# Layer 0's routed feed-forward: row lists from products of a place's low and high digits, made two experts ahead, with zeroes and two experts' weights loaded in the attention before

### What does this kernel compute?

```python
    x_flat = x.reshape(n, c)                      # 4096 rows, normalised
    scores = (x_flat @ Wg.T).T                    # 8 experts
    top_vals, token_idx = jax.lax.top_k(scores, capacity)      # capacity 512
    token_w = jax.nn.softmax(top_vals, axis=-1)
    xg = x_flat[token_idx]
    h = jax.nn.silu(jnp.einsum('eic,ehc->eih', xg, W1)) * jnp.einsum('eic,ehc->eih', xg, W3)
    y = jnp.einsum('eih,ech->eic', h, W2) * token_w[..., None]
    out = jnp.zeros_like(x_flat).at[token_idx.reshape(-1)].add(y.reshape(-1, c))
```

### Which lines change?

- The six weight loads of experts 0 and 1 and the zeroes for the last layer's buffer (in six pieces of two transfers, from a tile of zeroes that POOL sets) are issued by SP within attention's timetable. SP waits for the zeroes before barrier 1.
- The maximum of each expert and its spread over partitions are computed within rounds 0 to 3 of the search.
- A place is split in a high digit (which of four blocks of 128) and a low digit (0 to 127). The list of an expert is a product of a 128x128 one-hot tile of the low digit, as weights, with 20 columns: the block's five columns multiplied by the one-hot of the high digit. The result stands in the orientation that is needed, so that the copy of five rows and the turning go.
- The lists of experts 0 and 1 are made first; the list of e + 2 is prepared on VectorE within the hidden products of e, in four parts, and multiplied by TensorE after the down products of e. Four list buffers instead of two.
- TensorE turns the rows of expert e + 1 between the hidden and the down products of e. POOL runs gathers 0 and 1, then scatter e and gather e + 2.

```diff
+        ev += [(8 * i + 20, 1, "empty", (i,)) for i in range(6)] + [(8 * i + 72, 1, "ahead", (i,)) for i in range(2)]
...
+        def empty(i):
+            sp.wait_ge(sig("a_zero"), 1)
+            for d in c.xs_d:
+                rows = d.rearrange("(j p) c -> p j c", p=128)
+                n = rows.shape[1]
+                lo, hi = n * i // 6, n * (i + 1) // 6
+                sp.e.dma_start(rows[:, lo:hi, :], self.ZT.rearrange("p (a n) -> p a n", a=1)
+                               .broadcast_to([128, hi - lo, D])).then_inc(sig("a_xs"), 16)
...
-        walk(self.order, {"load_x": load_x, "fetch": fetch})
+        walk(self.order, {"load_x": load_x, "fetch": fetch, "empty": empty, "ahead": lambda e: experts.load_expert(sp, e)})
+        sp.wait_ge(sig("a_xs"), 16 * 12)
...
+        g.e.memset(self.ZT, 0.0).then_inc(sig("a_zero"), 1)
...
+    def load_expert(self, sp, e):
+        c, sig = self.c, self.c.sig
+        if e >= 2:
+            sp.wait_ge(sig("f_dnp"), 2 * (e - 2) + 2)
+        for dst, src in zip(self.FW[e % 2], ("F1T", "F3T", "F2T")):
+            sp.e.dma_start(dst, c.a[src][e].rearrange("(k p) n -> p k n", p=128)).then_inc(sig(f"f_w{e % 2}"), 16)
...
-        load_expert(0)
-        load_expert(1)
...
+        gather(1)
         for e in range(8):
-            if e + 1 < 8:
-                gather(e + 1)
             scatter(e)
+            if e + 2 < 8:
+                gather(e + 2)
...
+        gathered(0)
+        for e in range(8):
             for hc in range(4):
                 s.wait_ge(sig("f_hT"), 4 * e + hc - 1)
                 s.wait_ge(sig("f_upp"), 8 * e + 2 * hc + 1)
                 s.e.activation(self.SH[hc % 2], self.hidden_bank(e, 2 + 2 * hc), ACT.Silu).then_inc(sig("f_sh"), 1)
+            if e + 1 < 8:
+                gathered(e + 1)
...
+            if n == 0:
+                p.wait_ge(sig("f_mx"), 1)
+                tr(ps[0:1, 3, 0:128], sm[:, 8:9], c.idf[:]).then_inc(sig("f_mxp"), 1)
+            if n == 2:
+                p.wait_ge(sig("f_mx"), 2)
+                mm(ps[:, 3, 128:129], self.row[0:1, :], c.onf[0:1, 0:1], start=True, stop=True).then_inc(sig("f_mxp"), 1)
...
         def indices(e):
-            bank = ps[:, e % 2, :]
-            p.wait_ge(sig("f_r5"), e - 1)
+            bank = ps[:, e % 2, 0:20]
+            p.wait_ge(sig("f_ix"), e - 1)
+            p.wait_ge(sig("f_mv"), e + 1)
             for t in range(NT):
-                p.wait_ge(sig("f_oh"), NT * e + t + 1)
-                mm(bank[0:5, :], self.cols[:, t, e, 0:5], self.OH[t % 4], start=(t == 0),
-                   stop=(t == NT - 1)).then_inc(sig("f_ohp"), 1)
-            p.wait_ge(sig("f_ix"), e)
-            p.wait_ge(sig("f_r5"), e + 1)
-            for i in range(4):
-                k = tr(ps[:, 7, 8 * i:8 * i + 5], self.R5[e % 2][0:5, 128 * i:128 * i + 128], c.idf[0:5, 0:5])
-            k.then_inc(sig("f_ixp"), 1)
+                p.wait_ge(sig("f_oh"), 4 * e + t // 8 + 1)
+                i = mm(bank, self.OH[e % 2][:, t, :], self.MV[e % 2][:, t, :, :], start=(t == 0), stop=(t == NT - 1))
+            i.then_inc(sig("f_ixp"), 1)
...
         indices(0)
+        indices(1)
+        gathered(0)
         for e in range(8):
+            hidden(e)
             if e + 1 < 8:
-                indices(e + 1)
-            products(e)
+                gathered(e + 1)
+            down(e)
+            if e + 2 < 8:
+                indices(e + 2)
...
+            if n == 0:
+                v.e.tensor_reduce(sm[:, 8:9], S2, AX.X, ALU.max).then_inc(sig("f_mx"), 1)
+            if n == 1:
+                v.wait_ge(sig("f_mxp"), 1)
+                done(v.e.tensor_reduce(sm[0:1, 16:24], ps[0:1, 3, 0:128].rearrange("p (e b) -> p e b", b=16), AX.X, ALU.max,
+                                       negate=True))
+                v.e.tensor_copy(self.row[0:1, :].rearrange("p (e b) -> p e b", b=16),
+                                sm[0:1, 16:24].rearrange("p (e b) -> p e b", b=1)
+                                .broadcast_to([1, 8, 16])).then_inc(sig("f_mx"), 1)
+            if n == 3:
+                v.wait_ge(sig("f_mxp"), 2)
+                v.e.tensor_copy(sm[:, 9:10], ps[:, 3, 128:129]).then_inc(sig("f_neg"), 1)
             take()
...
+        POS, WT = GT, U
+        give(ts(POS, RK, -1.0, None, ALU.add))
         v.wait_ge(sig("f_ex"), 1)
-        give(v.e.scalar_tensor_tensor(out=J1, in0=U, scalar=1.0, in1=SEL, op0=ALU.mult, op1=ALU.mult,
+        give(v.e.scalar_tensor_tensor(out=J1, in0=self.EX, scalar=1.0, in1=SEL, op0=ALU.mult, op1=ALU.mult,
                                       accum_out=sm[:, 10:11]))
         take()
-        WT = U
+        done(v.e.tensor_copy(pos.rearrange("p e h b -> p h e b"),
+                             ps[:, 2, 0:256].rearrange("p (h e b) -> p h e b", h=2, e=8)))
+        take()
         done(v.e.reciprocal(sm[:, 11:12], ps[:, 1, 0:1]))
         give(ts(WT, J1, sm[:, 11:12], None, ALU.mult))
+        at, hi, lo = pos.rearrange("p e h b -> p (e h b)"), *(k.rearrange("p e t -> p (e t)") for k in (self.hi, self.lo))
+        done(ts(hi, at, 128.0, None, ALU.is_ge))
+        for k in (256.0, 384.0):
+            done(v.e.scalar_tensor_tensor(out=hi, in0=at, scalar=k, in1=hi, op0=ALU.is_ge, op1=ALU.add))
+        done(v.e.scalar_tensor_tensor(out=lo, in0=hi, scalar=-128.0, in1=at, op0=ALU.mult, op1=ALU.add))
+        def ones(e, part):
+            v.wait_ge(sig("f_ixp"), e - 1)
+            for t in range(8 * part, 8 * part + 8):
+                i = ts(self.OH[e % 2][:, t, :], self.io, self.lo[:, e, t:t + 1], None, ALU.is_equal)
+            i.then_inc(sig("f_oh"), 1)
+        def blocks(e):
+            v.wait_ge(sig("f_ixp"), e - 1)
+            v.settle()
+            tt(self.MV[e % 2], self.QU[:, NT * e:NT * e + NT, :].rearrange("p t (q f) -> p t q f", f=1)
+               .broadcast_to([128, NT, 4, 5]),
+               cols[:, e, :, 0:5].rearrange("p t (q f) -> p t q f", q=1).broadcast_to([128, NT, 4, 5]),
+               ALU.mult).then_inc(sig("f_mv"), 1)
+        def chosen(e):
+            ix, ws, wx = self.IX[e % 4]
+            if e >= 4:
+                v.wait_ge(sig(f"sa{e % 2}"), 64 * ((e - 4) // 2 + 1))
+            v.wait_ge(sig("f_ixp"), e + 1)
+            bv = ps[:, e % 2, 0:20].rearrange("p (i f) -> p i f", f=5)
+            done(v.e.tensor_copy(wx, bv[:, :, 2]))
+            done(tt(ws, wx, bv[:, :, 1], ALU.add))
+            v.did(tt(ws, ws, bv[:, :, 0], ALU.add))
+            done(ts(wx, bv[:, :, 4], 128.0, None, ALU.mult))
+            tt(ix, wx, bv[:, :, 3], ALU.add).then_inc(sig("f_ix"), 1)
...
+        v.did(tt(self.QU, hi.rearrange("p (n q) -> p n q", q=1).broadcast_to([128, 8 * NT, 4]),
+                 self.io[:, 0:4].rearrange("p (n q) -> p n q", n=1).broadcast_to([128, 8 * NT, 4]), ALU.is_equal))
+        for part in range(4):
+            ones(0, part)
...
+        for f in range(3):
+            k = v.e.tensor_copy(cols[:, :, :, f], rest)
+            if f < 2:
+                done(k)
+                done(tt(rest, rest, cols[:, :, :, f], ALU.subtract))
+        give(k)
+        v.wait_ge(sig("f_v2p"), hand + 1)
+        blocks(0)
+        blocks(1)
+        for part in range(4):
+            ones(1, part)
+        chosen(0)
+        chosen(1)
...
+                if e + 2 < 8:
+                    if hc == 0:
+                        blocks(e + 2)
+                    ones(e + 2, hc)
...
+            if e + 2 < 8:
+                chosen(e + 2)
```

More of the change, by code:

```diff
@@ L296, in score_bank, with sync @@
         return self.c.ps[:, 2 * (n % 2) + k, :]
-    def sync(self, sp):
+    def sync(self, sp, experts):
         c, sig = self.c, self.c.sig
@@ L578, in __init__ @@
         self.cnts, self.passed = w(3), w(4)
-        self.row, self.pw = w(128), w(4, 8, 16)
-        self.cols = w(NT, 8, 6, dt=BF16)
-        self.OH = w.many(4, 512, dt=BF16)
-        self.R5 = w.many(2, 512)
-        self.IX = [(w(4, dt=U32), w(4), w(4)) for _ in range(2)]
+        self.row, self.pos, self.wt, self.hi, self.lo = w(128), w(8, 2, 16), w(8, 2, 16), w(8, NT), w(8, NT)
+        self.cols = w(8, NT, 6, dt=BF16)
+        self.QU = w(8 * NT, 4, dt=BF16)
+        self.OH, self.MV = w.many(2, NT, 128, dt=BF16), w.many(2, NT, 4, 5, dt=BF16)
+        self.IX = [(w(4, dt=U32), w(4), w(4)) for _ in range(4)]
         self.XG = w.many(2, 4, D)
@@ L701, in scalar, with gathered @@
         s.wait_ge(sig("f_neg"), 1)
-        s.e.activation(self.U, self.S2, ACT.Exp, bias=self.sm[:, 9:10]).then_inc(sig("f_ex"), 1)
-        for e in range(8):
+        s.e.activation(self.EX, self.S2, ACT.Exp, bias=self.sm[:, 9:10]).then_inc(sig("f_ex"), 1)
+        def gathered(e):
             s.wait_ge(sig("f_upp"), 8 * (e - 1))
@@ L759, in tensor @@
         take()
-        tr(ps[0:1, 1, 0:128], sm[:, 8:9], c.idf[:]).then_inc(sig("f_p2v"), 1)
-        take()
-        mm(ps[:, 0, 0:1], self.row[0:1, :], c.onf[0:1, 0:1], start=True, stop=True).then_inc(sig("f_p2v"), 1)
+        for hh in range(2):
```

(23 more changed lines are left out.)

97 lines of the change are left out of this document (25 added, 72 removed), and 6 rows, old and new, of the table EARLIER.

### What did one profiled run look like?

The page is one execution under the profiler, slowest core; times in us unless marked ns, Lnnn a source line. Parts: engine busy times, 40 slices in busy tenths (PEclk is TensorE's granted clock), DMA queues, the critical chain, the costliest instruction groups (busy, mean ns, idle before and its releaser), DMA issues.

```text
span 3621.8 us, 64208 instructions
## 1 busy us (share of the span) xinstructions
PE 3163.6 (87%) x19455; PEld 2176.5 (60%) x19455; DVE 2715.6 (75%) x9951; ACT 2381.4 (66%) x7316; POOL 2119.0 (59%) x4101
## 2 busy tenths in 40 slices
PE   8999838884678999999999999999999997995974
PEld 5666524442455666666666676666676664763763
DVE  5666554434999999999999999999999843543334
ACT  6777510001688999999999999999999864331221
POOL 5666403323676777777777777777777632005356
PEclk9999969997888999999999999999999998997997
DMA  2000152323010000000000000000000000002887
GB/s 80 25 25 19 62 196 87 75 58 103 1 53 7 4 7 4 7 4 4 7 4 7 4 7 4 4 7 4 7 4 1 4 4 18 27 18 83 272 308 250
DMA packets 116654, 169.30 MB, mean 47 GB/s; under 512 B 10947, under 2 KB 95052, under 8 KB 116302
## 3 DMA queue, kind: packets, MB, share of 16 engines
q1 hardware_dynamic: 92662, 98.96, 8.3%
q0 software_dynamic: 23520, 66.24, 6.0%
q10 hardware_dynamic: 128, 0.00, 0.0%
HBM read 119.42 MB, written 45.74 MB: 46 GB/s over the span
## 4 chain that ended last, share of the span: by engine, by line
DVE 47%; PE 33%; ACT 7%; issue 5%; POOL 4%; DMA 3%; POOLq 0%; SPq 0%; DVEq 0%; ACTq 0%
DVE s_W L1189 8%; DVE s_W L1193 6%; DVE s_W L1175 4%; DVE s_W L1171 4%; DVE s_W L1180 4%; DVE s_W L1206 3%; PE ps L804 3%; PE ps L504 2%; PE ps L534 2%; PE ps L1370 2%; DVE s_st L195 2%; POOL expert_in L2390 2%; PE ps L520 2%; PE ps L1401 1%; PE ps L1348 1%
## 5 line engine op out<-in xcount | busy, mean ns | idle before, releaser
L1088 POOL TENSOR_SCALAR s_W<-s_W 128x256 f32<-128x256 f32 x512 | 600.8, 1173 | 62.9 <-DVE s_W L1193 15.2
L1189 DVE MATCH_REPLACE8 s_W<-s_W 128x256 f32<-128x256 f32 x1024 | 410.1, 407 | 0.0
L1382 PE MATMUL ps<-s_idf,s_W 128*128 128x128 f32 x2048 | 333.8, 286 | 55.4 <-ACT s_W L1286 54.5
L1193 DVE MAX8 s_W<-s_W 128x8 f32<-128x256 f32 x1024 | 379.7, 411 | 0.0
L1370 PE MATMUL ps<-s_W 64*128 64x256 f32 x2048 | 365.2, 433 | 14.7 <-DVE s_W L1551 7.3
L1092 POOL TENSOR_TENSOR s_W<-s_W 128x256 f32<-128x256 f32 x512 | 365.6, 735 | 20.5
L1382 PEld LDWEIGHTS ps<-s_idf,s_W 128*128 128x128 f32 x2048 | 228.5, 143 | 193.8 <-issue 138.5
L1391 PE MATMUL ps<-s_W 128*64 128x256 f32 x2048 | 285.0, 400 | 35.4 <-ACT s_W L1303 29.4
L1303 ACT ACTIVATE s_W<-ps 128x512 f32<-128x512 f32 x512 | 308.6, 603 | 10.7 <-PE ps L1382 5.4
L1295 ACT ACTIVATE s_W<-ps,s_W 128x256 f32<-128x256 f32 x512 | 237.5, 471 | 110.9 <-DVE s_W L1206 110.7
L1113 POOL TENSOR_SCALAR s_W<-s_W 128x256 f32<-128x256 f32 x512 | 248.8, 498 | 86.0 <-DVE s_W L1211 86.0
(11 more groups left out here) (394 smaller groups left out, 8322.2 us busy)
## 6 DMA issues: line engine op xcount, KB each, us to landing
s_W<-in_ctxT SPq DMA_DIRECT2D x64, 256.0 KB, 2.8
s_RC<-expert_in SPq DMA_DIRECT2D x78, 128.0 KB, 5.2
expert_out<-s_RC SPq DMA_DIRECT2D x78, 128.0 KB, 5.2
expert_in<-s_W SPq DMA_DIRECT2D x1, 7040.0 KB, 23.1
s_W<-in_ctx SPq DMA_DIRECT2D x16, 256.0 KB, 3.1
s_RB<-in_F1T SPq DMA_DIRECT2D x8, 512.0 KB, 3.7
s_RB<-in_F3T SPq DMA_DIRECT2D x8, 512.0 KB, 4.7
s_RB<-in_F2T SPq DMA_DIRECT2D x8, 512.0 KB, 6.0
```

The source lines that it names most:

```text
L1088: at.append(g.did(g.e.tensor_scalar(cm[:, h, :], sc[:, h, :], sm[:, 48 + 8 * h + 7:48 + 8 * h + 8], NEG, ALU.is_lt, ALU.mult)))
L1189: cut_at.append(v.did(v.e.match_replace(out=cut[:, h, :], in_to_replace=m8[rnd][h], in_values=cut[:, h, :], imm_value=-3e38)))
L1193: i = v.e.max(m8[rnd + 1][h], cut[:, h, :])
L1382: i = tr(bank[:, 256 * kc + 128 * h:256 * kc + 128 * h + 128], ee[:, h, 128 * kc:128 * kc + 128], c.idf[:])
```

### How long did it take before?

| | |
|---|---|
| time of three runs | 3619.1, 3622.57, 3624.81 us |
| profiled execution | 3623.91 us, its span 3621.8 us |
| PE, DVE, ACT, POOL busy | 87%, 75%, 66%, 59% of the span |
| chain that ended last | DVE 47%, PE 33%, ACT 7% |
| of it, line 804 | 3% |
| HBM over the span | 46 GB/s |

### What was expected?

TensorE was taken to bound the experts, with list-making between one expert's products and the next. Savings of 9.1 + 0.3 + 3.7 + 83.6 = 96.7 us from 3623.9 gave 3527, range 3509 to 3553.

### What happened to the run time?

The kernel now needs 2.6% less time.

| | before | after |
|---|---|---|
| median of the runs (8 each) | 3623.69 us (3613.98 to 3627.89) | 3528.68 us (3518.49 to 3533.43) |
| profiled execution, its span | 3623.91, 3621.8 us | 3536.53, 3534.7 us |

The ratio is 0.9738, 95% interval 0.9723 to 0.9752: 95 us faster. Forecast were 3527 and a range of 3509 to 3553. The profiled execution of after is 8 us above the median of its kernel.

What follows compares the result with a forecast made beforehand.

Steps and rivals of the forecast that it cites:

- Part 1: Normalising and scores: with the weight loads in attention, writes land sooner and VectorE's wait goes; 9.1 us saved.
- part 2: Zeroes written in attention: no cost there, and the wait for VectorE's own zeroes goes; 0.3 us saved.
- 27.67 us for twelve batches: Score stage: time from batch 3's scores to the last, where 12 x 1.54 = 18.5 would do.
- The rival of 29 us: Attention: zeroes delay the fetches fully, 29 us, 3556; chance 0.10 together with several rivals at once.
- Part 3: Head of the lists: first gather starts 21.7 us after the position step instead of 25.4; 3.7 us saved.
- it may be a price of the first use of that instruction: then it stays, as in my sum: First gather instruction: its 7.62 us, where others take 0.95, were kept in the sum.
- Part 4: Expert loop: a period of 23.8 us, the loop 188.4 against 272.0; 83.6 us saved.
- TensorE now has ... list products, 1.8 us in all: Expert loop: 32 list products per expert at 0.056 us each, 1.8 us of the period.
- this is what is late next: Expert loop: gathered rows land at 15.5 us after the down products, TensorE needs them at 15.8; 0.3 us slack.
- the slow start of the sum: Expert loop: the first expert's hidden products run partly at the half clock, 1.4 us more.
- a fall of the clock once per expert: Expert loop rival: seven times 1.6 us, 3538; chance 0.13 together with a head with dear one-hots.
- Late gathers: Expert loop rival: gathers queued behind scatters come 3.0 us beyond the slack, six times, 18 us, 3545; chance 0.11.

Runs made afterwards that it cites:

- alone 7.4 to 8.1: The kernel before with only the weight loads of experts 0 and 1 moved into attention; 3610.55 us, ratio 0.9957.
- 1.0001 alone: The kernel before with only the zeroes moved into attention; 3622.13 us, ratio 1.0001.
- before_again: The kernel before, unchanged, profiled once more; one run, 3622.01 us.
- list0_early: The changed kernel with the first list's arithmetic ahead of the second list's one-hots instead of behind them; 3523.38 us, ratio 0.9721.
- gather_first: The changed kernel with POOL issuing the gathers of e+2 ahead of the scatters of e; 3527.68 us, ratio 0.9727.
- lists_twice: The changed kernel with TensorE's 32 list products of experts 2 to 7 made twice; 3537.01 us, ratio 0.9781.
- ones_after: The changed kernel with one-hots and block product of e+2 behind expert e's outputs, not in the quarters of its hidden products; 3570.78 us, ratio 0.9847.

### Why was the prediction right, and where it was not?

**Part 1** (9.1 us, bounds 6 to 9.5): right in its mechanism, with a slip in its count. From the first load to the position step 94.1 became 85.4, or 93.4 became 85.9: 7.5 to 8.7 with the 0.3 of part 2; alone 7.4 to 8.1. VectorE's wait of 10.48 is gone, the step is 1.55 us a batch, and attention didn't move by more than its own spread, 433.3 to 436.2. "27.67 us for twelve batches" spans thirteen, from the third copy of scores to the sixteenth; at the steady step, with a last one of 0.86, these take 19.4, which leaves 8.3 and not 9.1 to save. Measured were 27.67 - 19.43 = 8.2.

**Part 2** (0 in attention, 0.3): right in that attention doesn't pay; 1.0001 alone. Of the 0.3 only 0.1 is seen, between the last copy of scores and the position step (58.3 us for 58.4). The rival of 29 us is out.

**Part 3** (3.7 us): the sum to the first gather was right, 21.88 us where 21.7 were forecast (one-hots 0.165 each for 0.15, digit table 1.23 for 1.1, two block products 1.56 for 1.5, casts 0.59 for 0.72). **The step that failed** is "it may be a price of the first use of that instruction: then it stays, as in my sum": a 7.62 us read in one execution was carried as a constant of the kernel. It isn't a price of the first use, 1.19 us in after. Nor do comparisons beside it bring it about by themselves, 1.20 in before_again and in list0_early. So the first hidden product came 9.8 us earlier in the pair of profiles, 5.0 against before_again, where 3.7 were forecast. What held the gather in that one execution stays open. It ended 0.13 us after the chain of comparisons did, so that comparisons that hold it out only sometimes remain possible. GPSIMD Engine Reference of the Trainium skill (2.1 Instruction dispatch) has the first call of a freshly loaded kernel pay about 6 us; the first gathers of the thirteen other profiles, at 1.19 to 1.20, don't show that, and the measurement decides.

**Part 4** (83.6 us): right in its mechanism, with one term mis-sized. Measured 86.1 (272.0 less 738.13 - 552.20 = 185.9). The period was 23.45 for 23.8. "TensorE now has ... list products, 1.8 us in all" was too much: the next hidden products start 0.8 us after the first list product. The gathered rows were forecast for 15.5 us after the last down product: 592.25 + 7.07 is 599.32, 0.65 us ahead of the next hidden product; the same 0.65 ahead of 576.52 are 575.87 for expert 0, and TensorE's transposes start at 591.32, 15.45 later. The slack of 0.3 us turned into a wait of 0.8, since TensorE was there sooner: a period is 15.7 to the down products, 6.9 for them and 0.8 for the lists, where 15.0, 7.0 and 1.8 were forecast, so that two misses of opposite sign hide in its 0.35; "this is what is late next" held, and gather_first and lists_twice show it from both sides. Hidden products ran in 13.98 from expert 1 on (15.65 for expert 0, the slow start of the sum, 1.4), without a fall of the clock once per expert; that rival is out here, and ones_after shows the gap that would have let it in. Late gathers, 18 us: out.

**What the prediction had no term for**: the clock in the blocks of the late layers, which gave back 16.3 us in the pair of profiles. The terms ahead of it sum to 854.25 - 751.77 = 102.5 us, not 96.7; less 15.4 behind the barrier, 87.1 between the profiles, and 95 between the medians. The 5.8 us too little ahead are 6.1 in part 3 and 2.5 in part 4, less 0.7 in parts 1 and 2 and 2.1 by which attention happened to be longer. Nothing stood in the sum for what is behind. So it is in part luck that 3527 lies so close to 3528.68: two misses of opposite sign. How often the runs without a profile have one, two or three such stretches wasn't seen; that they spread over 5 to 39 us within one kernel, while each further stretch costs about 8, is compatible with it and no more; the widest of these, 3617.16 to 3655.9 for the kernel before, is more than two further stretches explain.

### What carries over to other kernels?

Work for a later item belongs in the gaps of an engine while the bound engine is busy: moving the same one-hots out of the quarters cost 45 us of 86, part of it by the clock. A price read off one instruction that occurs once (7.62 us here) wants a second execution before it stands in a sum. When edits of 4 to 9 us no longer show in the median, read the stage: here they were all there, and the clock in layers that nobody had touched moved the profiles by as much, 9 us with a second slow stretch and 16 with a third.

### What did the runs show of the hardware?

The same 140 matmuls of a block take 29.7 us at clock 1.00 and 37.5 with one stretch of 17.1 us at 0.50, and that stretch came one, two or three times in five blocks of the same instructions. TensorE was busy for 18.23 of the 19.00 us ahead of a fall, and two profiles whose blocks started within 0.6 us of each other had one and three. The first indirect gather, beside back-to-back comparisons, took 1.20 us in five profiles, with 128x512 or 128x128 tiles, and 7.62 once; the 32 comparisons of 128x512 took 8.49 us beside the held gather and 8.98 to 8.99 beside four that passed. Zeroes written at 342 GB/s beside the gathers cost their instructions nothing: 1.19 us the first, 0.97 the second. Behind 32 bf16 products of a 128x128 weight tile by 20 columns the next work starts 0.81 us after the first of them, 25 ns each.
